# Nine columns per adjacency block, zeroed diagonals made in fp32 at landing, and batches of one block

**Profile.** How to read it: one execution, slowest core, us unless ns; L and a number is a source line. 1 busy time by engine, 2 the same in 40 slices (tenths; PEclk the granted TensorE clock), 3 DMA queues, 4 the chain that set the end, 5 groups by cost and what they waited for, 6 DMA issues and landing times.

```text
span 96.6 us, 3089 instructions; the slowest of 8 cores (95.1 to 96.6 us)
## 1 busy us (share of the span) xinstructions
PE 88.0 (91%) x1278; PEld 74.4 (77%) x1278; DVE 58.5 (61%) x223; ACT 40.7 (42%) x85; POOL 18.6 (19%) x39
## 2 busy tenths in 40 slices
PE   0998797998899899999999799999999999999990
PEld 0334336778786799998999747958999999999990
DVE  2270589777987893889898787503299075503221
ACT  6000689774841970017401449749366044300000
POOL 2000404130590089600000206314100000000000
DMA  1879999950000000000000000000000000000331
GB/s 60 225 215 282 302 321 331 312 200 12 10 0 0 0 7 0 0 7 0 3 7 3 0 0 0 7 0 0 7 0 0 7 0 0 7 0 0 86 87 52
DMA packets 3037, 6.15 MB, mean 64 GB/s; under 512 B 336, under 2 KB 1616, under 8 KB 3024
## 3 DMA queue, kind: packets, MB, share of 16 engines
q1 hardware_dynamic: 3024, 5.97, 20.4%
HBM read 5.44 MB, written 0.52 MB: 62 GB/s over the span
## 4 chain that ended last, share of the span: by engine, by line
PE 53%; DMA 15%; DVE 14%; SPq 6%; POOL 4%; ACT 3%; issue 2%; DVEq 0%
DMA A<-in_adj_dram 15%; PE psW L500 6%; PE psW L498 6%; PE psW L497 6%; SPq L199 5%; PE psT L497 3%; PE psT L500 3%; PE psT L498 3%; PE psY L497 3%; PE psY L500 3%; PE psY L498 3%; DVE ATl L736 3%; ACT Zh L305 2%; POOL AZh L223 2%; PE psY L513 1%
## 5 line engine op out<-in xcount | busy, mean ns | idle before, releaser
L500 PE MATMUL psW<-Zl,ATh 128*128 128x128 f16 x132 | 23.8, 219 | 0.0
L497 PE MATMUL psW<-Zh,ATh 128*128 128x128 f16 x132 | 23.8, 219 | 0.0
L498 PE MATMUL psW<-Zh,ATl 128*128 128x128 f16 x132 | 23.8, 219 | 0.0
L442 PE MATMUL psW<-idle_src,ident_bf 128*128 128x512 bf16 x37 | 11.6, 455 | 2.6 <-ACT ident_bf L327 2.6
L500 PEld LDWEIGHTS psW<-Zl,ATh 128*128 128x128 f16 x132 | 12.9, 98 | 0.1
L497 PEld LDWEIGHTS psW<-Zh,ATh 128*128 128x128 f16 x132 | 12.9, 98 | 0.0
L498 PEld LDWEIGHTS psW<-Zh,ATl 128*128 128x128 f16 x132 | 12.9, 98 | 0.0
L497 PE MATMUL psT<-Zh,ATh 128*128 128x128 f16 x72 | 12.5, 219 | 0.0
L498 PE MATMUL psT<-Zh,ATl 128*128 128x128 f16 x72 | 12.5, 219 | 0.0
L500 PE MATMUL psT<-Zl,ATh 128*128 128x128 f16 x72 | 12.5, 219 | 0.0
L287 ACT ACTIVATE ATh<-A,scale 128x1024 f16<-128x1024 f32 x8 | 9.0, 1144 | 6.8 <-DVE scale L704 6.8
(11 more groups left out here) (196 smaller groups left out, 205.8 us busy)
## 6 DMA issues: line engine op xcount, KB each, us to landing
A<-in_adj_dram SPq DMA_DIRECT2D x8, 512.0 KB, 11.7
x_in<-in_x_dram SPq DMA_DIRECT2D x2, 256.0 KB, 3.4
out_dram<-result SPq DMA_DIRECT2D x8, 64.0 KB, 1.7
w_in<-in_L_gnn_weight_dram SPq DMA_DIRECT2D x1, 448.0 KB, 15.0
w_in<-in_L_gnn_Ws_dram SPq DMA_DIRECT2D x1, 192.0 KB, 7.4
bias_b<-in_L_gnn_bias_dram SPq DMA_DIRECT2D x1, 64.0 KB, 14.5
```

The source lines that it names most:

```text
L442: nc.tensor.matmul(ps[:, :], ident_bf[:, :], idle_src[:, :], start=True, stop=True)
L497: nc.tensor.matmul(y_tile(p, t), h, z[:, k, :], start=first, stop=False)
L498: nc.tensor.matmul(y_tile(p, t), l, z[:, k, :], start=False, stop=False)
L500: last = nc.tensor.matmul(y_tile(p, t), h, zl[:, k, :], start=False, stop=(k == M - 1 and (p != 2 or t % 2 == 1)))
```

**Starting point.**

| | before |
|---|---|
| time, median of 3 runs | 98.24 us (97.8 to 98.51) |
| the profiled execution's own time | 98.63 us |
| its span on the slowest core (4) | 96.6 us |
| spans of the eight cores | 95.1 to 96.6 us |
| granted TensorE clock, every core | 1.000 |
| TensorE matmuls busy | 88.0 us (91%) |
| VectorE busy | 58.5 us (61%) |
| ScalarE busy | 40.7 us (42%) |
| GpSimd busy | 18.6 us (19%) |

**Computes.**

```python
def _layernorm(x, eps=1e-05):
    m = jnp.mean(x, -1, keepdims=True); v = jnp.var(x, -1, keepdims=True)
    return (x - m) / jnp.sqrt(v + eps)

def layer0(x, adj, Ws, bias):            # Chebyshev, K = 3; x (8, 1024, 128), adj (1024, 1024)
    A = adj * (1.0 - jnp.eye(n))         # the diagonal is zeroed here only
    deg = A.sum(axis=1)
    dinv = jnp.where(deg > 0, 1.0 / jnp.sqrt(deg), 0.0)
    L = -(dinv[:, None] * A * dinv[None, :])
    Tx1 = L @ x; Tx2 = 2.0 * (L @ Tx1) - x
    return x @ Ws[0] + Tx1 @ Ws[1] + Tx2 @ Ws[2] + bias

def layer1(x, adj, W):                   # two identical chains of powers, with the true diagonal
    x1 = adj @ x; x2 = adj @ x1; x3 = adj @ x2
    return sum of x, x1, x2, x3 (each of them twice but x) times their (128, 128) weights

h = relu(layernorm(x)); x = x + layer0(h, adj, Ws, bias)
h = relu(layernorm(x)); x = x + layer1(h, adj, W)
```

**Change tried.** The host orders the columns of each block so that its diagonal square comes first. The tiles A32, ATh and ATl have nine columns a block: column 0 is the true diagonal square, columns 1 to 7 the others, and column 8 the diagonal square with a zeroed diagonal, which GpSimd writes in fp32 as soon as the block has landed. The high and the low part are then made over columns 1 to 8, and column 0 is split later (diagonal_hi, diagonal_lo), for the products p = 2 to 4. The scale is made by one operation that writes the top byte of the float; every block is a batch of its own, and the Gram matrix of the first weights is the second batch. GpSimd takes four of the first eight normalised tiles from ScalarE, and transposes, weight products and copies of their results stand earlier in the queues. In layer 1's preparation VectorE's scales and the low part of the weights stand behind the first four tiles of the second state instead of ahead of them.

```diff
-SCALE_FIELD = 189
-BATCHES = ((0,), (1,), (2,), (3,), (4, 5), (6, 7, 8))
+SCALE_BYTE = 102.4
+ROOT_BYTE = 94.9
+BATCHES = ((0,), (8,), (1,), (2,), (3,), (4,), (5,), (6,), (7,))
...
-        A32 = sb("A32", [P, M, M, P])
-        ATh = sb("ATh", [P, M, M, P], F16)
-        ATl = sb("ATl", [P, M, M, P], F16)
-        AZh = sb("AZh", [P, M, P], F16)
-        AZl = sb("AZl", [P, M, P], F16)
+        A32 = sb("A32", [P, M, M + 1, P])
+        ATh = sb("ATh", [P, M, M + 1, P], F16)
+        ATl = sb("ATl", [P, M, M + 1, P], F16)
...
+        def column(t, k, zeroed):
+
+            if k == t:
+                return M if zeroed else 0
+            return k + 1 if k < t else k
+
...
+            def zero_diagonal(r):
+
+                pool.wait_ge(adj_landed[r], 16)
+                nc.gpsimd.affine_select(out=A32[:, r, M, :], in_=A32[:, r, 0, :], compare_op=ALU.not_equal, fill=0.0, base=0,
+                                        pattern=[[-1, P]], channel_multiplier=1).then_inc(zeroed, 1)
+
+            def normalise(ts):
+                pool.wait_ge(ln_shift, 1)
+                for t in ts:
+                    nc.gpsimd.tensor_scalar(xn[:, t, :], x_in[:, t, :], rstd[:, t:t + 1], shift[:, t:t + 1],
+                                            ALU.mult, ALU.add).then_inc(xn_pool, 1)
+
+            zero_diagonal(0)
             pool.wait_ge(w0_landed, 16)
             nc.gpsimd.tensor_tensor(wcat[0][:, 1, :], wcat[0][:, 1, :], wcat[0][:, 0, :], ALU.subtract).then_inc(w0_ready, 1)
             pool.wait_ge(w0_ready, 1)
             nc.gpsimd.tensor_scalar(wcat[0][:, 0, :], wcat[0][:, 0, :], 2.0, 1.0, ALU.mult, ALU.mult).then_inc(w0_ready, 1)
...
+            normalise(range(0, 2))
+            zero_diagonal(1)
+            normalise(range(2, Q))
+            for r in range(2, M):
+                zero_diagonal(r)
+
+            pool.wait_ge(alpha_ready, 1)
...
                 act.wait_ge(adj_landed[r], 16)
+                act.wait_ge(zeroed, r + 1)
                 act.wait_ge(scaled, batch_of(r) + 1)
-                nc.scalar.activation(ATh[:, r, :, :], A32[:, r, :, :], ACT.Copy,
+                nc.scalar.activation(ATh[:, r, 1:M + 1, :], A32[:, r, 1:M + 1, :], ACT.Copy,
                                      scale=scale[:, slot(r):slot(r) + 1]).then_inc(at_hi, 1)
+
+            def diagonal_hi(r):
+                nc.scalar.activation(ATh[:, r, 0, :], A32[:, r, 0, :], ACT.Copy,
+                                     scale=scale[:, slot(r):slot(r) + 1]).then_inc(diag_hi, 1)
...
             deviation(0, slice(0, M))
             adjacency_hi(0)
-            normalise(0, x_in, range(0, 3))
+            normalise(0, x_in, range(4, 7))
             adjacency_hi(1)
-            normalise(0, x_in, range(3, 5))
+            normalise(0, x_in, range(7, 8))
+            transposed(0, psW[2])
             adjacency_hi(2)
-            normalise(0, x_in, range(5, M))
+            transposed(1, psW[3])
             adjacency_hi(3)
-            transposed(0, psW[2])
             adjacency_hi(4)
             adjacency_hi(5)
-            transposed(1, psW[3])
+            g_to_sbuf(0)
             adjacency_hi(6)
+            g_to_sbuf(1)
             adjacency_hi(7)
-            g_to_sbuf(0)
-            g_to_sbuf(1)
+            hw_to_sbuf(0)
+            hw_to_sbuf(1)
             act.wait_ge(root_in_ready, 1)
             nc.scalar.activation(root[:, :], root_in[:, :], ACT.Sqrt).then_inc(root_ready, 1)
+            hw_to_sbuf(2)
+            hw_to_sbuf(3)
             act.wait_ge(z_scale, 1)
             for k in range(M):
                 act.wait_ge(g_copied, k // Q + 1)
                 split_hi(0, k, G[:, k, :], zw0[:, k:k + 1])
-            for i in range(Q):
-                hw_to_sbuf(i)
+            for r in range(M):
+                diagonal_hi(r)
...
             def split_degrees(r):
 
-                others = [k for k in range(M) if k != r]
                 pe.wait_ge(at_hi, r + 1)
-                for k in others:
-                    nc.tensor.matmul(deg_ps[:, r:r + 1], ATh[:, r, k, :], ones_16[:, :], start=(k == others[0]), stop=False)
-                pe.wait_ge(zd_hi, r + 1)
-                nc.tensor.matmul(deg_ps[:, r:r + 1], AZh[:, r, :], ones_16[:, :], start=False, stop=False)
-                if r < M - 1:
-                    pe.wait_ge(at_lo, r + 1)
-                pe.wait_ge(zd_lo, r + 1)
-                nc.tensor.matmul(deg_ps[:, r:r + 1], AZl[:, r, :], ones_16[:, :], start=False, stop=False)
+                for c in range(1, M + 1):
+                    nc.tensor.matmul(deg_ps[:, r:r + 1], ATh[:, r, c, :], ones_16[:, :], start=(c == 1), stop=False)
                 pe.wait_ge(at_lo, r + 1)
-                for k in others:
-                    last = nc.tensor.matmul(deg_ps[:, r:r + 1], ATl[:, r, k, :], ones_16[:, :], start=False,
-                                            stop=(k == others[-1]))
+                for c in range(1, M + 1):
+                    last = nc.tensor.matmul(deg_ps[:, r:r + 1], ATl[:, r, c, :], ones_16[:, :], start=False, stop=(c == M))
                 last.then_inc(degrees, 1)
...
             def adjacency(p, t, k):
 
-                if p < 2 and k == t:
-                    return AZh[:, t, :], AZl[:, t, :]
-                return ATh[:, t, k, :], ATl[:, t, k, :]
+                c = column(t, k, p < 2)
+                if c == 0:
+                    pe.wait_ge(diag_hi, t + 1)
+                    pe.wait_ge(diag_lo, t + 1)
+                return ATh[:, t, c, :], ATl[:, t, c, :]
...
@@ -528,56 +532,62 @@
                     nc.tensor.matmul(y_tile(2, t), h, Zl[0][:, k, :], start=False, stop=False)
 
             pe.wait_ge(ident_made, 3)
-            pe.wait_ge(consts, 5)
-            keep_clock_up(psW[0], 10)
-            keep_clock_up(psW[0], 6)
+            pe.wait_ge(consts, 7)
+            keep_clock_up(psW[0], 16)
             adjacency_gram(0)
             keep_clock_up(psW[0], 2)
             batch_total(0)
-            keep_clock_up(psW[0], 4)
+            keep_clock_up(psW[0], 2)
+            pe.wait_ge(w0_ready, 2)
+            gram_of([wcat[0][:, i, :] for i in range(NB[0])], gram_bank(M)).then_inc(gram, 1)
+            keep_clock_up(psW[0], 1)
+            batch_total(1)
             adjacency_gram(1)
-            keep_clock_up(psW[0], 2)
-            batch_total(1)
+            keep_clock_up(psW[0], 1)
+            batch_total(2)
             keep_clock_up(psW[0], 2)
             adjacency_gram(2)
-            keep_clock_up(psW[0], 4)
-            batch_total(2)
+            pe.wait_ge(xn_pool, Q)
+            norm_transposes(0, psW[2])
             keep_clock_up(psW[0], 1)
+            batch_total(3)
+            split_degrees(0)
+            pe.wait_ge(xn_act, Q)
+            norm_transposes(1, psW[3])
             adjacency_gram(3)
-            split_degrees(0)
+            keep_clock_up(psW[0], 1)
+            batch_total(4)
+            split_degrees(1)
             adjacency_gram(4)
-            keep_clock_up(psW[0], 2)
-            batch_total(3)
-            pe.wait_ge(xn_act, Q)
-            norm_transposes(0, psW[2])
-            split_degrees(1)
+            for t in range(0, 2):
+                first_products(t)
+            batch_total(5)
+            split_degrees(2)
             adjacency_gram(5)
-            keep_clock_up(psW[0], 4)
-            batch_total(4)
-            pe.wait_ge(xn_act, M)
-            norm_transposes(1, psW[3])
-            pe.wait_ge(w0_ready, 2)
-            gram_of([wcat[0][:, i, :] for i in range(NB[0])], gram_bank(M)).then_inc(gram, 1)
+            for t in range(2, 4):
+                first_products(t)
+            batch_total(6)
+            split_degrees(3)
             adjacency_gram(6)
-            split_degrees(2)
+            for t in range(4, 6):
+                first_products(t)
+            batch_total(7)
+            split_degrees(4)
             adjacency_gram(7)
-            split_degrees(3)
-            batch_total(5)
-            for t in tiles(0):
+            for t in range(6, M):
                 first_products(t)
-            split_degrees(4)
-            for t in tiles(1):
-                first_products(t)
+            batch_total(8)
+            split_degrees(5)
             second_products(0)
-            split_degrees(5)
             second_products(1)
             split_degrees(6)
-            keep_clock_up(psT[0], 1)
+            second_products(2)
             split_degrees(7)
-            second_products(2)
+            second_products(3)
             pe.wait_ge(f_col, 1)
             nc.tensor.matmul(f_ps, ones_bf[:, :], squares_bf[:, 1:2, 1], start=True, stop=True).then_inc(f_sum, 1)
-            second_products(3)
+            pe.wait_ge(g_copied, 2)
+            keep_clock_up(psW[0], 4)
...
             product_behind(1, 3, M - 2)
-            product(1, M - 2, range(Q + 2))
-            pe.wait_ge(xn_act, M + 1)
+            pe.wait_ge(xn_act, Q + 1)
```

(162 more changed lines are left out.)

26 lines of the change are left out of this document (removed).

**Effect.** Run time went up by 0.62%.

| | before | after |
|---|---|---|
| time, median (14 runs each, side by side) | 98.56 us | 99.07 us |
| ratio, 95% interval | | 1.0062 (1.0034 to 1.0091) |
| profiled execution: its own time | 98.63 us | 99.20 us |
| its span on the slowest core | 96.6 us (core 4) | 97.5 us (core 6) |
| TensorE / VectorE / ScalarE busy | 88.0 / 58.5 / 40.7 us | 87.0 / 61.4 / 41.9 us |

The account below looks back on a forecast made before the run. The prediction took the kernel as bounded by when the first products can start and TensorE's work behind that. Its terms: 98.24 - 0.65 (front) - 0.35 (layer 1's chain) = 97.24; forecast 97.2 us, range 96.1 to 98.6.

Parts of the forecast that it names:

- Splitting true diagonals later costs nothing, as both engines have room.: Later diagonal splits add eight small operations each to ScalarE and VectorE, in stretches with room; credited as nothing.
- way to the other side: Strongest case against a gain: slowed GpSimd normalisations and a delayed weight split, ending at 99.3 us; over 1% slower given 0.13.
- The chain of scales and the low part of the weights only moves ahead of the low part of the transposed state; credit 0.35.: Layer 1's preparation: VectorE's chain moves behind the first four states, where TensorE waits 0.7 us; 0.35 us gained.
- The front gains 0.65.: Ahead of the first product: 0.35 from diagonal zeros made at landing plus 0.3 from an earlier last low part.
- term of 0.35: Between last low part and reading of degrees: zeros made at landing shrink the 0.84 us, gaining 0.35.
- term of 0.3: Scales of one operation and one-block batches bring the last low part forward by up to 1.2 us; 0.3 credited.
- 0.5 us for the delayed weight split: Part of the case for a slowdown: the later weight split adds 0.5 us ahead of the second layer's products.
- 1.5 us for a front held up by slowed GpSimd tiles: Part of the case for a slowdown: slowed normalisations hold first transposes, the third high part and later ones by 1.5 us.

**Why the prediction was wrong.**

Forecast were 97.2 us in a range from 96.1 to 98.6; measured were 99.07 us, above that range, and instead of a gain of 1.0 us a slowdown of 0.6% (0.3 to 0.9%).

**Main cause.** The change loses 1.36 us behind the start of the first product, and gains less than that elsewhere. The larger loss, 0.80 us, is the low parts of four true diagonals, which the change puts on VectorE just while GpSimd makes its additions of the bias and of the residual. There they take 4.50 us instead of 1.46, so VectorE comes late to the maximum with which the chain of bounds for the later scales begins, and TensorE stands 0.69 us in the middle of the first product. With the four low parts moved elsewhere the time from first product to last matmul fell from 63.5 to 62.7 us and the kernel took 97.86 us against 98.14 before the change. The smaller loss, 0.58 us, is the order of layer 1's preparation: with the old order alone put back that time fell to 62.9 us, and the kernel took 98.23 us against 98.14. With both undone and the rest of the change kept it was 62.12 us, as before the change (62.15), and the kernel took 97.63 us against 98.21, 0.6% faster.

**"Splitting true diagonals later costs nothing, as both engines have room."** This step failed first, and it cost 0.80 us. The room was there: with the four moved away VectorE is idle for 2.95 us in that place, and in the kernel before it was for 1.53 us. The step asked only for room on the two engines and did not look at what GpSimd does in that stretch: 5 us of additions without a break, from 35.5 to 40.6. Three of the four low parts took 1.35 us each, each of them begun just behind the start of one addition of 1.32 us and ended just behind its end, where such an operation takes 0.35 us with GpSimd idle. A price stood in the kernel before already: there the step alpha, 128x8 elements (L830, at 35.35), took 1.12 us beside the same additions, and 0.22 us in the changed kernel ahead of them. Delaying the additions alone brought the four down to 1.46 us with nothing changed on VectorE, which settles why they were long. It did not help the time, since the additions then met a scaling of 5x5 elements in the same chain (bdiag), which took 0.98 instead of 0.22 us, and TensorE waited 0.6 us for that.

The Trainium skill, in "SBUF — State Buffer", section "Who interferes with whom", states that a VectorE instruction with two SBUF inputs contends with a GpSimd instruction that reads SBUF, and that the one that comes second blocks until the other is done. The traces agree: the low parts read two tiles in SBUF (A32 and ATh), began 0.11 us behind the additions and took 1.35 us beside their 1.32 us, while first_sum, an operation of the same size with one input in PSUM, kept its 0.34 us beside the same additions.

The forecast knew of this effect, in the other direction: its way to the other side had GpSimd's normalised tiles slowed while VectorE writes low parts. That was seen in the front. Timeline of the kernel after, 13.4 to 13.8 us:

```profile
13.27 1.28 DVE L728 SCALAR_TENSOR_TENSOR ATl<-A,scale,ATh 128x1024 f16<-128x1024 f32 x1
13.33 1.54 POOL L236 TENSOR_SCALAR xn<-x_in,rstd,shift 128x128 f32<-128x128 f32 x1
```

Here GpSimd came second and took 1.54 us for a tile that takes 0.45 us otherwise. The same effect was not asked for behind the first product, where it decided the outcome.

**"The chain of scales and the low part of the weights only moves ahead of the low part of the transposed state; credit 0.35."** The sign was wrong: it cost 0.58 us. The 0.7 us wait for the normalised tile was read as time that a shorter chain would give back. But in the new order it is VectorE, through the low part of the transposed state (hTl), that sets the start of layer 1's weight products. In the old place the 2 us of scales and weights were done partly while VectorE would have waited for the second state's first tile anyway (1.02 us idle in the changed kernel); in the new place all of them stand ahead of hTl. The transposes did come earlier, by 0.93 us against the kernel with the old order put back, but TensorE's queue had been cut to match, with six pairs of the product moved behind them. So the wait for the normalised tile stayed at 0.7 us, TensorE waited 0.35 us more for hTl, and the weight products began 0.59 us later. VectorE's order and TensorE's were only put back together, so their shares are open.

**"The front gains 0.65."** In the two profiled executions it gained 0.48 us. The term of 0.35 for the 0.84 us between the last low part and the reading of the degrees gave nothing (0.92 us after), because TensorE was in weight products when that low part ended and not waiting for GpSimd. The term of 0.3 was too small: the last low part ends 0.56 us earlier, at 27.96 instead of 28.52. Another 0.3 us went from the part of the device time outside the slowest core's span, 2.03 us before and 1.70 after, for which the forecast had no term. Together they come to 0.8 us, near the credited 0.65, and that nearness is luck.

**The way to the other side that was named** gave 99.3 us, near the measured 99.07, and this is luck in the main. Its 0.5 us for the delayed weight split fits the 0.58 that the new order cost. Its 1.5 us for a front held up by slowed GpSimd tiles were not seen: the tiles were slowed, two of them taking 1.98 us where the first two had taken 0.89, and TensorE waited 0.9 us for them, but the front was shorter all the same. The 0.80 us of the low parts were not in it. How much longer the front is than it could be for the slowed tiles was not tried.

**What to carry to other kernels.**

Room on an engine is not room for an operation until one has looked at what its neighbour does at that time: read VectorE's and GpSimd's timelines of the same stretch together, and take the price of an operation from a row that ran under the same company. A wait that goes to a chain is not given back by moving work out of that chain if the work lands ahead of the next result that the same engine owes; follow both results before crediting either. And a delayed piece of work takes its collision with it, so after moving it, look for the next operation that it meets. Last, when the loss behind a fixed point and the change of the total do not add up, compare the device time with the longest span before crediting the difference to a stage.

**What the runs showed of the hardware.**

- The same four VectorE operations (fp32 and fp16 in SBUF to fp16, 128x128) took 4.50 us beside GpSimd additions of 128x512 fp32 (one of 0.67 us and three of 1.35), and 1.46 us beside the end of one addition of 128x384. With GpSimd idle they took 0.35 us each by their rows, which overlap a little: three in a row took 0.87 us.
- The other way round, GpSimd's normalisation of 128x128 fp32 took 1.54 us when it began 0.06 us behind a VectorE low part of 1.28 us, and 0.45 us otherwise.
- A tiny operation can wait as long as a large one: bdiag, 5x5 elements in SBUF, took 0.22 us alone and 0.98 us beside an addition of 128x512.
- Not every operation is hit: beside the same additions a VectorE operation with one input in PSUM and one in SBUF stayed at 0.34 us, a maximum over PSUM at 0.28, and, in the kernel before, a reduction over one SBUF tile of 128x8 at 0.16.
- Behind the first product a core's time repeats within 0.04 us over eight cores, also on the one whose mean granted clock was 0.963 (0.90 ahead of the first product, 1.00 behind it). The start of the first product is spread over 1.5 us before the change (30.37 to 31.85): the last block's Gram matmuls start at 20.11 to 21.59 us, and the first product follows 10.24 to 10.26 us behind them on every core. So a difference of a tenth of a per cent can be read from the part behind the first product in a single execution.
